# The last layer norm of a decoder layer: ScalarE normalises all blocks, VectorE only measures, and every group has its own small buffers

## The chip, the cores and the metric

One Trainium2 chip, and of it one core. The metric is the time on the device in microseconds for one execution of the whole kernel. Three executions of the kernel before took 1460.97 to 1463.3 us, with a median of 1461.67; a fourth was recorded by the hardware profiler, and its rows are the ones shown here.

## The reference

A decoder layer over x of shape (8, 512, 256), so 4096 tokens of 256 values, in float32. Each of three sublayers is added to its input and normalised:

```
def _layernorm(x, axis=-1, eps=1e-05):
    m = jnp.mean(x, axis=axis, keepdims=True)
    v = jnp.var(x, axis=axis, keepdims=True)
    return (x - m) / jnp.sqrt(v + eps)

x = _layernorm(x + attention(x))              # 16 heads, with a layer norm of its own inside
x = _layernorm(x + cross_attention(x, ctx_1024, phi))
x = _layernorm(x + mixture_of_experts(x))     # 8 experts, 2 chosen for each token, 256 -> 1024 -> 256
```

Only the last of these layer norms is touched: for each of the 4096 tokens the mean and the variance over 256 values, and then (x - mean) / sqrt(variance + 1e-5).

## The kernel before, in words

The kernel runs in three stages. In the first, a loop over 32 units of 128 tokens computes both attentions and the routing, in software-pipelined steps. It stores the input of the last sublayer, x, to the DRAM tensor `sums`, and scatters the tokens to the regions of their experts. In the second, a loop over 71 tiles of 128 tokens computes the experts (TensorE: lines 814 and 827, ScalarE: the gelu in line 944, VectorE: line 1205), and GpSimd adds each tile's result to the rows of `sums` with an indirect DMA (line 610), one at a time.

The third stage is the last layer norm. It starts when the last of these DMAs has landed (SP waits for the semaphore `s_fs`). The 4096 tokens are split into 8 groups (`GROUPS`) of 512 tokens; in a group each of the 128 partitions holds 4 tokens (`LAST`), and a "block" is one of these four, 128 partitions by 256 values. The tiles: `tot`, the sums as loaded, and `fout`, the output, both in `arena1`, with room for all 8 groups; and small tiles of two buffers each, used by groups in turn: `fst` (the statistics by bn_stats), `fmv` (mean and variance), `fve` (variance + eps), `frs` (the reciprocal root) and `fnb` (-mean times that).

What each engine does in this stage:

- SP (lines 513 to 520) issues the eight loads of `tot` at once, 512 KB each (line 515), then for each group waits for both halves (`s_ly`, `s_la`) and issues the store of 512 KB (line 519).
- VectorE (lines 1215 to 1238): for group g it waits for the load, and from group 2 on for `s_la` of group g-2, as the small buffers are used again. Then come four bn_stats (line 1222), four bn_aggr (line 1226) and the add of eps (line 1229). After that it turns to group g-1: it waits for `s_lr`, makes `fnb` (line 1233) and normalises the first two blocks with a tensor_scalar each (line 1236).
- GpSimd (line 617) computes `frs` = `fve` to the power -0.5, one instruction of 128x4 for each group.
- ScalarE (line 955) waits for `fnb` and normalises the other two blocks, each with one activation: Identity with `frs` as scale and `fnb` as bias.

The order of work on each engine is the order in the program, and engines wait for each other by semaphores. The kernel's functions that the diff touches, with the lines of the profile:

Of the kernel before, what the change touches and what calls it, by code (L numbers as in the profile page):

```python
# [5 lines left out]
F32 = mybir.dt.float32  # L6
# [5 lines left out]
ALU = mybir.AluOpType  # L12
# [3 lines left out]
P = 128  # L16
# [22 lines left out]
LAST = 4  # L39
GROUPS = T // (P * LAST)  # L40
# [53 lines left out]
def build_decoder(nc, a, out):  # L94

    ctx = ExitStack()
    with ctx:
        def sb(name, shape, dt):
            return ctx.enter_context(nc.sbuf_tensor("b_" + name, shape, dt))
# [4 lines left out]
        def sem(name):  # L104
            return ctx.enter_context(nc.semaphore("s_" + name))
# [13 lines left out]
        half = sb("half", [P, 1], F32)  # L119
# [14 lines left out]
        arenaf = sb("arenaf", [P, 2 * ET * FF], F32)  # L134
# [94 lines left out]
        yo = vx[:, 0:2 * E].rearrange("p (a e) -> p a e", a=2)  # L229
        tot = arena1[:, 0:GROUPS * LAST * E].rearrange("p (a e) -> p a e", e=E)  # L230
        fout = arena1[:, GROUPS * LAST * E:2 * GROUPS * LAST * E].rearrange("p (a e) -> p a e", e=E)
        fst = sb("fst", [P, 2, LAST, 6], F32)
        fmv = sb("fmv", [P, 2, LAST, 2], F32)
        fve = sb("fve", [P, 2, LAST], F32)
        frs = sb("frs", [P, 2, LAST], F32)
        fnb = sb("fnb", [P, 2, LAST], F32)


        pm = ps("pm", [P, 2, S], F32)
# [99 lines left out]
        s_ln = sem("last_ln_steps")  # L339
        s_nb = sem("last_bias")  # L340
        s_lr = sem("last_rstd")
        s_ly = sem("first_half_normalised")
        s_la = sem("second_half_normalised")
        s_out = sem("output_stored")


# [47 lines left out]
        def _(sp):  # L394
# [119 lines left out]
            for g in range(GROUPS):  # L514
                sp.dma_start(tot[:, g * LAST:(g + 1) * LAST, :], sums[g * LAST * P:(g + 1) * LAST * P, :].rearrange("(p a) e -> p a e", a=LAST)).then_inc(s_rl[g], 16)
            for g in range(GROUPS):
                sp.wait_ge(s_ly, g + 1)
                sp.wait_ge(s_la, g + 1)
                sp.dma_start(out[g * LAST * P:(g + 1) * LAST * P].rearrange("(p a) e -> p a e", a=LAST), fout[:, g * LAST:(g + 1) * LAST, :]).then_inc(s_out, 16)
            sp.wait_ge(s_out, 16 * GROUPS)  # L520
# [3 lines left out]
        def _(pool):  # L524
# [89 lines left out]

            for g in range(GROUPS):
                pool.wait_ge(s_ln, 3 * g + 3)
                pool.tensor_tensor(frs[:, g % 2, :], fve[:, g % 2, :], half[:].to_broadcast([P, LAST]), ALU.pow).then_inc(s_lr, 1)


        @block.tensor  # L620
# [214 lines left out]
        def _(act):  # L835
# [115 lines left out]

            for g in range(GROUPS):
                act.wait_ge(s_nb, g + 1)
                for u in range(LAST // 2, LAST):
                    last = act.activation(fout[:, g * LAST + u, :], tot[:, g * LAST + u, :], ACT.Identity,
                                          bias=fnb[:, g % 2, u:u + 1], scale=frs[:, g % 2, u:u + 1])
                last.then_inc(s_la, 1)


# [1 line left out]
        def _(dve):  # L961
# [252 lines left out]

            for g in range(GROUPS + 1):
                if g < GROUPS:
                    i = g % 2
                    dve.wait_ge(s_rl[g], 16)
                    if g >= 2:
                        dve.wait_ge(s_la, g - 1)  # L1220
                    for u in range(LAST):
                        last = dve.bn_stats(fst[:, i, u, :], tot[:, g * LAST + u, :])
                    last.then_inc(s_ln, 1)
                    dve.wait_ge(s_ln, 3 * g + 1)
                    for u in range(LAST):
                        last = dve.bn_aggr(fmv[:, i, u, :], fst[:, i, u, :])
                    last.then_inc(s_ln, 1)
                    dve.wait_ge(s_ln, 3 * g + 2)
                    dve.tensor_scalar(fve[:, i, :], fmv[:, i, :, 1], EPS, None, ALU.add).then_inc(s_ln, 1)
                if g > 0:  # L1230
                    g, i = g - 1, (g - 1) % 2
                    dve.wait_ge(s_lr, g + 1)
                    dve.scalar_tensor_tensor(out=fnb[:, i, :], in0=fmv[:, i, :, 0], scalar=-1.0, in1=frs[:, i, :],
                                             op0=ALU.mult, op1=ALU.mult).then_inc(s_nb, 1)
                    for u in range(LAST // 2):
                        last = dve.tensor_scalar(fout[:, g * LAST + u, :], tot[:, g * LAST + u, :], fmv[:, i, u, 0:1], frs[:, i, u:u + 1],
                                                 ALU.subtract, ALU.mult)
                    last.then_inc(s_ly, 1)
    return nc


# [50 lines left out]
```

## Time and profile before

| | us |
|---|---|
| median of 3 runs | 1461.67 (1460.97 to 1463.3) |
| the profiled execution, its own time | 1459.03 |
| its span in the profile | 1457.2 |
| from the first load of the last stage (1423.93) to the end | 33.27 |

The profile's times count from the start of the span. PE is TensorE's matmul and PEld its weight load, DVE is VectorE, ACT is ScalarE, POOL is GpSimd, SP is the engine that issues the plain DMAs. `b_` stands ahead of a tile's name in SBUF; `b_arena` is the tile in which both `tot` and `fout` lie. The numbers after L are lines of the kernel. In an order in time, "x4" means four instructions of the same line merged into one row.

### The profile page before, as it was taken

The numbers are of one execution on the slowest core, as the hardware profiler recorded it, in microseconds if no ns is written. First come the engines' busy times: TensorE is split into PE (matmuls) and PEld (weight loads), VectorE is DVE, ScalarE is ACT, GpSimd is POOL, SyncE is SP. The second block draws the span as 40 slices with busy tenths as digits, with TensorE's granted clock in tenths as the row PEclk, the third lists the DMA queues.
The fourth block names the chain that finished last, engine by engine and source line by source line (L and its number), as shares of the span: only waits on it lengthen the run. The fifth ranks groups of instructions, "written<-read, shape, count | busy, mean of one in ns | idle before, by whom it ended". The sixth has DMA issues, their size and how long they took to land.

```text
span 1457.2 us, 29023 instructions
## 1 busy us (share of the span) xinstructions
PE 1292.8 (89%) x8862; PEld 899.0 (62%) x8863; DVE 853.1 (59%) x2341; ACT 642.3 (44%) x1387; POOL 398.1 (27%) x431
## 2 busy tenths in 40 slices
PE   3689999999989999999998974999999999999990
PEld 1335454454545454454544444999999999999980
DVE  2577887878787887878787644333333333333325
ACT  0056555565656555565656641333333333333322
POOL 3012232323223231323222323322222222222222
PEclk8699999999999999999999986999999999999995
DMA  4243323222222323222221562222222222222216
GB/s 141 81 144 107 94 75 99 76 88 87 83 94 79 97 75 104 71 91 85 82 86 61 201 240 87 45 36 37 35 37 37 39 34 38 37 36 36 36 19 234
DMA packets 93309, 119.04 MB, mean 82 GB/s; under 512 B 29760, under 2 KB 68928, under 8 KB 91040
## 3 DMA queue, kind: packets, MB, share of 16 engines
q1 hardware_dynamic: 79440, 98.79, 21.0%
q0 software_dynamic: 13776, 19.09, 7.5%
q8 instruction: 49, 0.80, 0.2%
q14 instruction: 44, 0.36, 0.1%
HBM read 59.62 MB, written 31.93 MB: 63 GB/s over the span
## 4 chain that ended last, share of the span: by engine, by line
PE 77%; DVE 13%; issue 5%; ACT 1%; POOL 1%; DMA 1%; SPq 0%; DVEq 0%; POOLq 0%; ACTq 0%
PE p_pv L827 17%; PE p_pm L763 9%; PE p_pm L814 9%; PE p_pe L814 9%; PE p_pv L786 8%; DVE b_nmx L1133 6%; PE p_pz L639 5%; PE p_pz L740 4%; PE p_pz L693 4%; PE p_pz L732 2%; PE p_pz L671 2%; PE p_pz L679 2%; PE p_pz L686 1%; PE p_pv L712 1%; DVE b_arena L1019 1%
## 5 line engine op out<-in xcount | busy, mean ns | idle before, releaser
L926 ACT ACTIVATE b_arena<-p_pe 128x1024 f32<-128x1024 f32 x256 | 262.0, 1023 | 271.0 <-PE p_pe L768 263.7
L1133 DVE TENSOR_REDUCE b_nmx<-p_pm 128x2 f32<-128x1024 f32 x256 | 311.8, 1218 | 70.8 <-PE p_pm L763 70.6
L827 PE MATMUL p_pv<-b_arena,b_kx 128*128 x1136 | 256.8, 379 | 0.0
L763 PE MATMUL p_pm<-b_halves 32*128 32x512 f32 x1024 | 192.3, 451 | 71.2 <-DVE b_nmx L1133 37.6
L610 POOL DMA_INDIRECT sums<-b_vx,b_kept x71 | 143.3, 2018 | 357.7 <-DVE b_vx L1205 318.3
L827 PEld LDWEIGHTS p_pv<-b_arena,b_kx 128*128 128x128 f32 x1136 | 210.6, 190 | 25.6
L1205 DVE SCALAR_TENSOR_TENSOR b_vx<-p_pv,b_kept,b_bw 128x256 f32<-128x256 f32 x71 | 34.4, 484 | 307.7 <-PE p_pv L827 229.7
L768 PE MATMUL p_pe<-b_halves 32*128 32x512 f32 x1024 | 188.5, 444 | 1.4 <-ACT b_arena L926 1.2
L763 PEld LDWEIGHTS p_pm<-b_halves 32*128 32x128 f32 x1024 | 79.3, 187 | 149.6 <-DVE b_nmx L1133 78.7
L548 POOL TENSOR_TENSOR b_rs<-b_ve,b_half 128x1 f32<-128x1 f32 x96 | 61.2, 637 | 369.2 <-DVE b_ve L978 368.2
L944 ACT ACTIVATE b_kx<-p_pm,b_b 128x128 f32<-128x128 f32 x288 | 82.1, 368 | 173.6 <-PE p_pm L814 173.6
L944 ACT ACTIVATE b_kx<-p_pe,b_b 128x128 f32<-128x128 f32 x280 | 79.8, 368 | 170.4 <-PE p_pe L814 170.4
L814 PE MATMUL p_pm<-b_x1t,b_arenaf 128*128 128x128 f32 x1152 | 136.8, 278 | 0.0
L814 PEld LDWEIGHTS p_pm<-b_x1t,b_arenaf 128*128 128x128 f32 x1152 | 133.9, 195 | 0.1
L814 PE MATMUL p_pe<-b_x2t,b_arenaf 128*128 128x128 f32 x1120 | 130.8, 275 | 0.0
L786 PE MATMUL p_pv<-b_arena 128*17 128x512 f32 x1024 | 129.0, 599 | 0.0
L814 PEld LDWEIGHTS p_pe<-b_x2t,b_arenaf 128*128 128x128 f32 x1120 | 127.8, 192 | 0.0
L1187 DVE COPY b_arenaf<-b_arena 128x2048 f32 x71 | 87.1, 1227 | 40.1 <-issue 34.8
L584 POOL DMA_INDIRECT sorted_x<-b_pl,b_slot x64 | 65.2, 1019 | 100.4 <-DVE b_pl L1111 90.7
L768 PEld LDWEIGHTS p_pe<-b_halves 32*128 32x128 f32 x1024 | 76.8, 183 | 7.6 <-ACT b_arena L926 5.9
L639 PE MATMUL p_pz<-b_arena 128*128 128x512 f32 x128 | 71.1, 683 | 10.8 <-POOL b_before L541 10.8
L567 POOL TENSOR_TENSOR b_arena<-b_arena 128x512 fp32r<-128x512 f32 x32 | 41.5, 1298 | 139.5 <-ACT b_arena L868 139.5
(154 smaller groups left out, 1682.1 us busy)
## 6 DMA issues: line engine op xcount, KB each, us to landing
b_halves<-b_arena SPq DMA_DIRECT2D x128, 128.0 KB
b_arena<-in_w SPq DMA_DIRECT2D x16, 1024.0 KB, 6.2
b_xg<-sorted_x SPq DMA_DIRECT2D x71, 129.0 KB, 2.0
b_halves<-b_arena SPq DMA_DIRECT2D x32, 256.0 KB
b_phi<-in_phi SPq DMA_DIRECT2D x32, 256.0 KB, 2.9
values<-b_arena SPq DMA_DIRECT2D x32, 136.0 KB, 1.7
b_arena<-values SPq DMA_DIRECT2D x128, 34.0 KB, 1.9
b_arena<-in_xt SPq DMA_DIRECT2D x32, 128.0 KB, 2.4
```

The costliest lines, as they stand in the source:

```text
L584: pool.indirect_dma_start(sorted_x, bass.IndirectOffsetOnAxis(ap=slot[:, g, c:c + 1], axis=0), pl[:, g, c, :], None, bounds_check=NE * REG ...
L610: pool.indirect_dma_start(sums, bass.IndirectOffsetOnAxis(ap=kept[:, t.r, 1:2].bitcast(U32), axis=0), yo[:, t.r % 2, :], None, bounds_chec ...
L639: last = nc.tensor.matmul(pz[:, 0, :], xt[:, front.r, e, :], wqkv[:, e, 0:2 * E], start=e == 0, stop=e == ET - 1)
L763: done = nc.tensor.matmul(pm[:, i, :], q[peak.r][r, j * P:j * P + P], k[peak.r][r, :], start=first, stop=last)
L768: done = nc.tensor.matmul(pe_[:, i, :], k[soft.r][r, j * P:j * P + P], q[soft.r][r, :], start=first, stop=last)
L786: nc.tensor.matmul(osum[OW * h:OW * h + VW, :], vs[:, u.r, h, jj * VW:jj * VW + VW], prob[:, (jj * HEADS + h) * S:(jj * HEADS + h + 1) * S ...
L814: last = nc.tensor.matmul(hbank[:, c // 4, (c % 4) * P:(c % 4) * P + P], w1f[:, t.r % 2, e * FF + c * P:e * FF + c * P + P], xT[:, e, :], ...
L827: last = nc.tensor.matmul(pv[:, o.r % 2, 0:E], hidden[o.r % 2][:, c * P:c * P + P], arena2[:, bass.ds(expert * (FC * E) + c * E, E)], star ...
L926: act.activation(prob[:, c0:c0 + 2 * S], pe_[:, :, :].rearrange("p a s -> p (a s)"), ACT.Exp, scale=0.25).then_inc(s_exp, 1)
L944: last = act.activation(hidden[t.r % 2][:, c * P:c * P + P], (pm, pe_)[t.r % 2][:, c // 4, (c % 4) * P:(c % 4) * P + P], ACT.Gelu, bias=b1 ...
L1133: dve.tensor_reduce(nmx[:, peak.r % 2, c0:c0 + NJ + 1:NJ], pm[:, :, :], AX.X, ALU.max, negate=True).then_inc(s_red, 1)
L1187: dve.tensor_copy(w1f[:, n.r % 2, :], w1[:, bass.ds(expert * (ET * FF), ET * FF)]).then_inc(s_fw, 1)
```

## The change

In the last layer norm:

- The second half's line of ScalarE now covers all four blocks of each group, and VectorE's tensor_scalar are gone.
- The small tiles have one buffer for each of the 8 groups. They lie in `arenaf`, which held the experts' weights in the stage before, and the five small tiles of their own are gone.
- VectorE no longer waits for `s_la` ahead of bn_stats.
- SP waits for one semaphore ahead of each store.

```diff
-        fst = sb("fst", [P, 2, LAST, 6], F32)
-        fmv = sb("fmv", [P, 2, LAST, 2], F32)
-        fve = sb("fve", [P, 2, LAST], F32)
-        frs = sb("frs", [P, 2, LAST], F32)
-        fnb = sb("fnb", [P, 2, LAST], F32)
+        rest = [arenaf[:, 0:GROUPS * LAST * 6], arenaf[:, 1024:1024 + GROUPS * LAST * 2]]
+        fst, fmv = (t.rearrange("p (g a w) -> p g a w", g=GROUPS, a=LAST) for t in rest)
+        fve, frs, fnb = (arenaf[:, 2048 + 512 * n:2048 + 512 * n + GROUPS * LAST].rearrange("p (g a) -> p g a", g=GROUPS) for n in range(3))
...
-        s_ly = sem("first_half_normalised")
-        s_la = sem("second_half_normalised")
+        s_la = sem("rows_normalised")
...
             for g in range(GROUPS):
-                sp.wait_ge(s_ly, g + 1)
                 sp.wait_ge(s_la, g + 1)
...
-                pool.tensor_tensor(frs[:, g % 2, :], fve[:, g % 2, :], half[:].to_broadcast([P, LAST]), ALU.pow).then_inc(s_lr, 1)
+                pool.tensor_tensor(frs[:, g, :], fve[:, g, :], half[:].to_broadcast([P, LAST]), ALU.pow).then_inc(s_lr, 1)
...
                 act.wait_ge(s_nb, g + 1)
-                for u in range(LAST // 2, LAST):
+                for u in range(LAST):
                     last = act.activation(fout[:, g * LAST + u, :], tot[:, g * LAST + u, :], ACT.Identity,
-                                          bias=fnb[:, g % 2, u:u + 1], scale=frs[:, g % 2, u:u + 1])
+                                          bias=fnb[:, g, u:u + 1], scale=frs[:, g, u:u + 1])
                 last.then_inc(s_la, 1)
...
-                    i = g % 2
+                    i = g
                     dve.wait_ge(s_rl[g], 16)
-                    if g >= 2:
-                        dve.wait_ge(s_la, g - 1)
                     for u in range(LAST):
                         last = dve.bn_stats(fst[:, i, u, :], tot[:, g * LAST + u, :])
...
-                    g, i = g - 1, (g - 1) % 2
+                    g = i = g - 1
                     dve.wait_ge(s_lr, g + 1)
...
-                    for u in range(LAST // 2):
-                        last = dve.tensor_scalar(fout[:, g * LAST + u, :], tot[:, g * LAST + u, :], fmv[:, i, u, 0:1], frs[:, i, u:u + 1],
-                                                 ALU.subtract, ALU.mult)
-                    last.then_inc(s_ly, 1)
```

## Rows read from the trace of the kernel before

**Rows 1.** The page: the span, and each engine's busy time and instructions.
```profile
span 1457.2 us, 29023 instructions
...
PE 1292.8 (89%) x8862; PEld 899.0 (62%) x8863; DVE 853.1 (59%) x2341; ACT 642.3 (44%) x1387; POOL 398.1 (27%) x431
```

**Rows 2.** A stretch, its length; PE, PEld, DVE, ACT, POOL busy; clock; DMA share; GB/s.
```profile
1423.93:1457.20 33.27, 0.00 (x0) 0.00 (x0) 21.32 (x96) 8.72 (x16) 9.26 (x8) 0.50 0.65 252
```

**Rows 3.** The chain of waits in group 3: start, length, what.
```profile
1436.17 1.42 DVE b_fst L1222 x4
...
1438.29 1.10 ACT b_arena L955 x2
```

**Rows 4.** The waits behind 1424 us: who, for whom, total, times, longest.
```profile
DVE b_fst L1222 <- DMA b_arena<-sums: 9.4, 1, 9.4
DVE b_fst L1222 <- ACT b_arena L955: 3.5, 6, 0.6
```

**Rows 5.** Order in time, groups 0, 1, 6, 7: start, length, instruction [idle before].
```profile
1427.62 1.40 DVE L1222 BATCH_NORM_STATS2 b_fst<-b_arena 128x6 f32<-128x256 f32 x4 [9.37 <-DMA b_arena<-sums]
...
1429.47 0.17 DVE L1229 TENSOR_SCALAR b_fve<-b_fmv 128x4 f32<-128x4 f32 x1
1429.55 1.40 DVE L1222 BATCH_NORM_STATS2 b_fst<-b_arena 128x6 f32<-128x256 f32 x4
...
1431.66 1.09 ACT L955 ACTIVATE b_arena<-b_arena,b_fnb,b_frs 128x256 f32<-128x256 f32 x2 [19.63 <-DVE b_fnb L1233]
...
1446.11 1.41 DVE L1222 BATCH_NORM_STATS2 b_fst<-b_arena 128x6 f32<-128x256 f32 x4 [0.58 <-ACT b_arena L955]
...
1448.04 0.15 DVE L1233 SCALAR_TENSOR_TENSOR b_fnb<-b_fmv,b_frs 128x4 f32<-128x4 f32 x1
1448.11 0.73 DVE L1236 TENSOR_SCALAR b_arena<-b_arena,b_fmv,b_frs 128x256 f32<-128x256 f32 x2
...
1448.23 1.09 ACT L955 ACTIVATE b_arena<-b_arena,b_fnb,b_frs 128x256 f32<-128x256 f32 x2 [2.22 <-DVE b_fnb L1233]
1449.42 1.41 DVE L1222 BATCH_NORM_STATS2 b_fst<-b_arena 128x6 f32<-128x256 f32 x4 [0.58 <-ACT b_arena L955]
...
1452.73 0.16 DVE L1233 SCALAR_TENSOR_TENSOR b_fnb<-b_fmv,b_frs 128x4 f32<-128x4 f32 x1 [0.57 <-POOL b_frs L617]
...
1453.43 0.59 ACT L955 ACTIVATE b_arena<-b_arena,b_fnb,b_frs 128x256 f32<-128x256 f32 x1
1454.09 0.33 SPq L519 DMA_DIRECT2D out_x<-b_arena  x1
```

**Rows 6.** Groups of instructions: form, count, busy us, mean ns, idle before.
```profile
L907 ACT ACTIVATE b_arenaf<-b_arenaf,b_nmx 128x512 f32<-128x512 f32 x32 | 22.8, 713 | 7.6 <-DVE b_nmx L1046 7.6
...
L907 ACT ACTIVATION_READ_ACCUMULATOR b_arenaf<-b_arenaf,b_nmx 128x1 f32 x32 | 6.1, 191 | 0.0
...
L1236 DVE TENSOR_SCALAR b_arena<-b_arena,b_fmv,b_frs 128x256 f32<-128x256 f32 x16 | 5.8, 407 | 0.0
```

**Rows 7.** Single lines, 955 and 515: least, median, most; first and last start.
```profile
L955 ACT ACTIVATE b_arena<-b_arena,b_fnb,b_frs x16: 583/592/602, 1431.7 to 1453.4; 128x256 f32<-128x256 f32 x16
...
L515 SPq DMA_DIRECT2D b_arena<-sums x8: 331/438/496, 1423.9 to 1427.3; - x8
...
DMA to landing us min/median/max: 3.7/8.0/11.4
```

**Rows 8.** DMA issues: load 2, last store (KB each, us from issue to landing).
```profile
b_arena<-sums SPq DMA_DIRECT2D x1, 512.0 KB, 6.8
...
out_x<-b_arena SPq DMA_DIRECT2D x1, 512.0 KB, 2.7
```

**Rows 9.** Stretches, columns as in rows 2: loads and stores mixed; the last store.
```profile
1432.00:1434.00 2.00, 0.00 (x0) 0.00 (x0) 1.42 (x5) 0.75 (x2) 0.82 (x1) 0.50 1.04 418
1434.00:1436.00 2.00, 0.00 (x0) 0.00 (x0) 1.52 (x9) 1.02 (x2) 1.04 (x1) 0.50 0.95 328
...
1454.00:1456.00 2.00, 0.00 (x0) 0.00 (x0) 0.00 (x0) 0.02 (x1) 0.00 (x0) 0.50 0.97 389
```

## The prediction

> **What bounds the kernel now.** I read the page first: span 1457.2 us, TensorE busy in 89% of it [rows 1]. That share says nothing on the stage that changes, so the second view is the stretch behind 1423.93 us, where the first load of the last stage is issued: 33.27 us in which TensorE does nothing, VectorE works 21.32 us, ScalarE 8.72, GpSimd 9.26, and the DMA engines are at 65% [rows 2]. No engine is full there; something is serial. Every edit lies in this stretch: the first instruction that the diff touches is the first bn_stats, at 1427.62.
>
> The chain of waits tells what is serial [rows 3]. In each group it goes through VectorE's four bn_stats (1.42), its small steps, then two activations of ScalarE (1.10), and behind them the next group's bn_stats. So VectorE stands still while ScalarE normalises, and ScalarE stands still while VectorE measures. The table of waits confirms it: bn_stats waited for the activation 6 times, 3.5 us in all [rows 4]. The 6 are groups 2 to 7, those that wait for a free small buffer. For a load it waited once, for the first.
>
> The order in time gives the cadence [rows 5]. bn_stats of group 6 starts at 1446.11, of group 7 at 1449.42: 3.31 us. Its parts: bn_stats to fnb 1.93 (1446.11 to 1448.04), fnb to the activation 0.19 (to 1448.23), the pair of activations 1.09 (to 1449.32), the way back to VectorE 0.10. The last activation ends at 1453.43 + 0.59 = 1454.02, the last store is issued at 1454.09 and lands 2.7 later [rows 8]; 0.4 behind that the span is over. From the last activation to the end: 3.2 us.
>
> **The change part by part.**
>
> *The wait of bn_stats for s_la goes.* With a buffer for each group VectorE waits only for its load and, for fnb, for GpSimd. Its own work in a group was 1.93 to fnb, 0.07 to 0.08 from fnb to what follows (1448.04 to 1448.11), and the pair of tensor_scalar, 0.73 less the 0.08 by which an instruction overlaps the next (fve starts at 1429.47, runs 0.17, and bn_stats starts at 1429.55): 2.66 in all. The wait alone is worth 3.31 - 2.66 = 0.65 us per group.
>
> *Sixteen tensor_scalar go (5.8 us busy, 407 ns each) [rows 6].* The pair takes another 0.65 out of a group. VectorE's cadence becomes 1.93 + 0.08 = 2.01 us.
>
> *What is late next: the loads.* VectorE will ask for load 0 at 1427.62, load 1 at 1429.55, load 2 at 1431.55, and the others 2.01 apart, load 7 at 1441.6. The loads are issued from 1423.9 to 1427.3, 0.48 apart; load 2 lands 6.8 behind its issue, at 1424.9 + 6.8 = 1431.7, and load 7 lands 11.4 behind, at 1438.7 [rows 7, 8]. Load 2 costs up to 0.15; from there they land 1.4 apart, faster than VectorE asks. Stores are what could slow them, and the first store starts 1.0 later than now, behind four activations instead of two. I price the loads at 0.1: bn_stats of group 2 at 1431.6, of group 7 at 1431.6 + 5 x 2.01 = 1441.65, fnb of group 6 at 1443.6. Bounds 0 and 0.2.
>
> *GpSimd's pow.* It keeps its eight instructions. Where fnb waits for it, in the last group, it comes 1.46 behind the add of eps (which starts 1.85 behind bn_stats, as 1429.47 behind 1427.62; now 1449.42 + 1.85 = 1451.27, and fnb at 1452.73). In all other groups fnb is asked for 2.01 behind, so 0.55 is in hand. Were the cover gone, the 0.55 is what VectorE's cadence would lose before GpSimd showed. The last group: 1441.65 + 1.85 + 1.46 = 1444.96, and + 0.19 = 1445.15 for its first activation, if ScalarE is free.
>
> *Sixteen more activations.* Two in a row take 1.09 and one 0.59 [rows 5], so each further one adds 0.50, and four take 2.09. Another group can follow 2.00 behind if the overlap of 0.09 survives the semaphore between groups, 2.09 if not; a wait that is met already did not break it on VectorE (bn_stats of group 1 at 1429.55, above). So ScalarE and VectorE come out within 5% of each other, and ScalarE ends last, since it still has group 6 when fnb 7 is there. With the overlap: group 6 starts at 1443.6 + 0.19 = 1443.8, group 7 at 1445.8, end 1447.9. Without: from 1431.66 eight times 2.09, end 1448.4. I take 1448.1, nearer to the overlap that the rows show. It is 1454.0 now: gain 5.9 (5.6 to 6.1).
>
> Does an activation cost more with VectorE busy beside it all the time? The sixteen of now ran beside tensor_scalars on the same tile and spread only from 583 to 602 ns [rows 7]. Bounds for one in a row: 0.50 below, and above the 713 ns of the activation of 512 columns from SBUF [rows 6], twice the columns. I take 0.50, the row of the same form.
>
> At this point the Trainium skill speaks against the change. *ScalarE: Activation LUTs*, section "Rules for kernel authors", says that add and multiply belong on VectorE, not ScalarE, as it is faster there per element. The rows agree on the price (a pair is 0.73 on VectorE, 1.09 on ScalarE), and by that rule ScalarE would become this stage's bound. That is the first rival below.
>
> *The stores.* Eight of 512 KB, spaced 3.31 now, 2.0 then. Loads and stores are 16 x 524 KB = 8.39 MB. With both in flight the DMA moved 418 and 328 GB/s over 2 us each, with the last store alone 389 [rows 9]. At 328, from 1425 on, all bytes would be through by 1450.6. One store takes 0.524 MB / 389 = 1.35 us, less than 2.0, so the backlog behind the loads (stores 0 to 2 at 1438.7) gains 0.65 per group on the supply and is gone by about 1443. The last store, issued at 1448.2, finds an empty queue and takes its 2.7. Bounds: no less than 2.7, and 1.3 more if one store is still ahead of it.
>
> *Buffers, semaphore, code.* The new buffers lie in arenaf, which the experts have finished with by then, with the same shapes. SP waits for one semaphore instead of two, and the one left is that of the engine that ends last: nothing. The small tiles were the last to be allocated, so no other tile moves. None of the work of the first 1424 us is edited; I price it at 0.
>
> The sum: last activation ends at 1448.1, + 3.2 = span 1451.3 in place of 1457.2. The profiled execution took 1459.03, 1.83 over its span; so 1453.1 with the change. The median of the runs shown is 1461.67, 2.6 over the profiled one, and the forecast against it is 1461.67 - 5.9 = 1455.8.
>
> **The rivals.**
>
> *ScalarE becomes the bound by more than I allow.* It stands on 0.50 us per block. At 0.60, its time if nothing overlaps in a long row, the stage ends at 1431.66 + 32 x 0.60 = 1450.9: gain 3.1, time 1458.6. At the upper bound of 0.71 it ends at 1454.4 and nothing is gained: 1462.0. For it: all rows are of pairs with 2.2 us of rest between. Against: within the pair the second adds 0.50, and the spread is 19 ns. 7 in 100.
>
> *The stores queue up.* If loads and stores, now pressed together, ran at 290 GB/s, the bytes would end at 1425 + 28.9 = 1453.9 and the span at 1454.3: gain 2.9, time 1458.8. For it: the DMA was at 65% [rows 2] and gets the same work in less time. Against: 328 to 418 where it was pressed [rows 9]. 4 in 100.
>
> *It turns slower.* One mechanism: in a row of four, beside VectorE, each activation holds the engine as long as one with a second pass, 713 + 191 = 0.90 us (the exp and its accumulator read [rows 6]). The stage then ends at 1431.66 + 32 x 0.90 = 1460.5, 6.4 later: 1468.1. It decides from (1454.02 - 1431.66) / 32 = 0.70 per block on. No row of 256 columns is near. 2 in 100.
>
> *The change does not do what it says.* If loads were the real holdup and the wait for ScalarE stood only before them, bn_stats would stay 3.31 apart: 1461.7. Against it: one wait for a load [rows 4], and load 7 landed at 1438.7, 10.7 us before its bn_stats. 1 in 100.
>
> **How the numbers follow.** The forecast has 86 in 100: 1455.8, 1455.6 to 1456.1 by its terms, and about 1.5 more each way, as three runs of one kernel lie 2.3 apart. The range reaches to the first rival at 0.60 and nearly to the stores' delay: 1453.6 to 1458.6. About 0.2%, 2.9 us, is what a measurement of this kernel tells from no change; the forecast gain is 0.40%. Faster 0.89, same 0.08 (half of the first two rivals, and the spread), slower 0.03.
>
> **What would show it.** bn_stats 2.0 us apart from group 1 on, none behind an activation; four activations in 2.09, their groups 2.0 to 2.1 apart; fnb waiting for GpSimd in the last group only; the last store landing 2.7 behind its issue; and from the first bn_stats to the end of the last activation 20.5 us instead of 26.4. It is wrong if an activation in a row adds over 0.55, if bn_stats waits for loads 3 to 7 over 0.2 us, if stores of the last third take over 4 us to land, or if the stretch ahead of the first load differs by over 1 us.

## The result

| | us |
|---|---|
| kernel before, 4 runs | 1461.32 (1460.58 to 1463.3) |
| changed kernel, 4 runs | 1452.22 (1451.14 to 1457.11) |
| ratio, 95% interval | 0.9942 (0.9917 to 0.9967) |
| profiled execution before / after | 1459.03 / 1457.11 |
| its span before / after | 1457.2 / 1455.3 |

The change makes the kernel faster, by 9.1 us between the medians, 0.58% (0.33% to 0.83%). The forecast was 1455.8 with a range from 1453.6: the time lies 1.4 us below the range. The two profiled executions differ by only 1.9 us in their spans, less than the 5.9 that was forecast and the 9.1 between the medians, and the first thing to find out is why. The split of the span tells it (stretch, length, then PE, PEld, DVE, ACT, POOL busy, clock, DMA share, GB/s), of the changed kernel:

```profile
0.00:1428.83 1428.83, 1298.51 (x8862) 901.74 (x8863) 831.56 (x2245) 633.41 (x1371) 388.11 (x423) 0.97 0.28 77
1428.83:1455.30 26.47, 0.00 (x0) 0.00 (x0) 15.60 (x80) 16.02 (x32) 8.10 (x8) 0.50 0.81 317
```

The last stage takes 26.47 us where it took 33.27 [rows 2]: 6.8 us less. The stretch ahead of it, in which nothing was edited, took 1428.83 instead of 1423.93 us: 4.9 us more in this one execution. So there are two questions: why 6.8 and not 5.9 in the stage, and what moves the first 1425 us.

### The profile page after: what moved, and what is told of

It is laid out like the page before. It is cut to its first block, busy times and chain, and to the rows that moved or that the text cites. A ratio compares the mean times of both kernels' runs of the same rounds, so it can differ in the third digit from the quotient of the medians.

```text
span 1455.3 us, 29009 instructions
## 1 busy us (share of the span) xinstructions
PE 1298.5 (89%) x8862; PEld 901.7 (62%) x8863; DVE 847.2 (58%) x2325; ACT 649.4 (45%) x1403; POOL 396.2 (27%) x431
## 4 chain that ended last, share of the span: by engine, by line
PE 78%; DVE 13%; issue 5%; ACT 2%; DMA 1%; POOL 1%; SPq 0%; DVEq 0%; ACTq 0%; POOLq 0%
PE p_pv L823 17%; PE p_pm L759 10%; PE p_pm L810 9%; PE p_pe L810 9%; PE p_pv L782 8%; DVE b_nmx L1129 6%; PE p_pz L635 5%; PE p_pz L736 4%; PE p_pz L689 4%; PE p_pz L728 2%; PE p_pz L667 2%; PE p_pz L675 2%; PE p_pz L682 1%; PE p_pv L708 1%; PE p_pz L799 1%
```

## The profile after: the last stage

The order in time (start, length, instruction, idle before) of groups 0 to 3 and of the end:

```profile
1432.23 1.41 DVE L1216 BATCH_NORM_STATS2 b_arenaf<-b_arena 128x6 f32<-128x256 f32 x4 [8.88 <-DMA b_arena<-sums]
...
1434.17 1.40 DVE L1216 BATCH_NORM_STATS2 b_arenaf<-b_arena 128x6 f32<-128x256 f32 x4
...
1436.09 0.16 DVE L1227 SCALAR_TENSOR_TENSOR b_arenaf<-b_arenaf 128x4 f32<-128x4 f32 x1
1436.16 1.40 DVE L1216 BATCH_NORM_STATS2 b_arenaf<-b_arena 128x6 f32<-128x256 f32 x4
1436.26 1.01 POOL L613 TENSOR_TENSOR b_arenaf<-b_arenaf,b_half 128x4 f32<-128x4 f32 x1 [0.87 <-DVE b_arenaf L1223]
1436.28 16.02 ACT L951 ACTIVATE b_arena<-b_arena,b_arenaf 128x256 f32<-128x256 f32 x32 [19.14 <-DVE b_arenaf L1227]
...
1438.16 1.40 DVE L1216 BATCH_NORM_STATS2 b_arenaf<-b_arena 128x6 f32<-128x256 f32 x4
1438.26 1.01 POOL L613 TENSOR_TENSOR b_arenaf<-b_arenaf,b_half 128x4 f32<-128x4 f32 x1 [0.98 <-DVE b_arenaf L1223]
...
1446.00 0.17 DVE L1223 TENSOR_SCALAR b_arenaf<-b_arenaf 128x4 f32<-128x4 f32 x1
...
1446.15 1.40 DVE L1216 BATCH_NORM_STATS2 b_arenaf<-b_arena 128x6 f32<-128x256 f32 x4
...
1447.99 0.17 DVE L1223 TENSOR_SCALAR b_arenaf<-b_arenaf 128x4 f32<-128x4 f32 x1
1448.07 0.15 DVE L1227 SCALAR_TENSOR_TENSOR b_arenaf<-b_arenaf 128x4 f32<-128x4 f32 x1
...
1449.28 0.16 DVE L1227 SCALAR_TENSOR_TENSOR b_arenaf<-b_arenaf 128x4 f32<-128x4 f32 x1 [1.06 <-POOL b_arenaf L613]
```

Against [rows 5]: bn_stats, once 3.31 apart, is now 2.00 apart from 1434.17 on, and none of its rows carries an idle time before it but the first. ScalarE's 32 activations have become one row of 16.02 us: 0.50 each, with no gap between groups at all. fnb of the last group is there at 1449.28, but ScalarE works to 1452.30. It is ScalarE that ends last, as forecast.

The waits behind 1415 us (who, for whom, total, times, longest):

```profile
ACT b_arena L951 <- DVE b_arenaf L1227: 19.1, 1, 19.1
...
DVE b_arenaf L1216 <- DMA b_arena<-sums: 8.9, 1, 8.9
...
DVE b_arenaf L1227 <- POOL b_arenaf L613: 1.1, 1, 1.1
```

Beside [rows 4]: bn_stats waiting for the activation 6 times is gone; it waits for a load once, and fnb for GpSimd once, in the last group.

## The experiments

Ten experiments follow, with nine kernels, each timed in turns with the kernel before. The three sets of the table (e1 to e4, e5 to e8, e9 and e10) ran on three different chips, so a median is compared only with that of its own set. Each diff below shows the lines that matter; the lines that make the other engines fit are left out. "Stage" is the time from the issue of the first load of the last stage to the end of the span, in the profiled execution.

| kernel | median (lowest to highest) | ratio to before (95%) | stage |
|---|---|---|---|
| before, beside e1 to e4 (23 runs) | 1459.14 (1458.0 to 1463.53) | | 33.27 [rows 2] |
| e1 changed kernel | 1452.29 (1451.58 to 1456.88) | 0.9956 (0.9943 to 0.9968) | 26.56 |
| e2 no wait, halves kept | 1457.07 (1453.8 to 1459.39) | 0.9977 (0.9966 to 0.9989) | 29.20 |
| e3 all on ScalarE, two buffers | 1466.02 (1465.74 to 1470.57) | 1.0045 (1.0033 to 1.0058) | 40.49 |
| e4 place of buffers alone | 1459.73 (1457.86 to 1463.39) | 1.0005 (0.9994 to 1.0017) | 33.32 |
| before, beside e5 to e8 (17 runs) | 1460.8 (1458.59 to 1463.99) | | |
| e5 last group shared | 1453.76 (1451.31 to 1456.93) | 0.9956 (0.9944 to 0.9969) | 26.05 |
| e6 changed kernel, TensorE warm | 1454.11 (1451.56 to 1456.99) | 0.9964 (0.995 to 0.9978) | 26.62 |
| e7 before, TensorE warm | 1459.75 (1455.49 to 1463.85) | 0.9993 (0.9981 to 1.0005) | 33.09 |
| e8 shared and warm | 1453.27 (1450.66 to 1456.15) | 0.9953 (0.9941 to 0.9966) | 25.95 |
| before, beside e9 and e10 (11 runs) | 1459.46 (1457.75 to 1463.23) | | |
| e9 last two groups shared | 1451.65 (1450.11 to 1455.41) | 0.9946 (0.9931 to 0.996) | 25.15 |
| e10 changed kernel | 1451.85 (1451.16 to 1456.53) | 0.9958 (0.9942 to 0.9973) | 26.70 |

**The changed kernel once more.** No edit.

> The changed kernel once more, against the kernel before on the same chip. The last stage, from the first load's issue to the end of the span, went from 33.27 to 26.47 us in the two traces: 6.8 us. The medians differ by 9.1. Theory A: the stage is all that the change does, the rest is spread of the first 1425 us (TensorE's granted clock in the first 60 us and around 850 to 950 differed between the two traces, 4.9 us the other way), and more runs of both draw the gain toward 6.8 us (6 to 8). Rival B: the change also shortens something ahead of the last stage, and the gain stays at 9 us or more.

Measured: 6.85 us between the medians (1459.14 and 1452.29), and 7.6 in e10 beside other runs of before. Theory A agrees: more runs drew the gain from 9.1 toward the stage's 6.8. Most runs of either kernel lie in one of two groups, early or late, some 4.6 us apart, and with that goes the clock that TensorE was granted over the whole execution. Of the 23 runs of before, thirteen took 1458.0 to 1459.2 (clock 0.962), five 1462.5 to 1463.5 (0.956 to 0.957), and the other five lie between. Of the six in e1, four took 1451.6 to 1452.5 (0.964) and two 1456.3 and 1456.9 (0.959). Early against early: 1458.8 and 1452.0, 6.8 us. Late against late: 1463.3 and 1456.6, 6.7 us. The groups are not always so clear: beside e5 to e8, eight of the 17 runs of before took 1460.5 to 1461.4. The stage is steadier than the whole time: 33.09 to 33.32 us in three traces with the old order of waits (before, e4, e7), 26.47 to 26.70 in four of the changed kernel (after, e1, e6, e10).

**The wait alone.** Eight buffers in arenaf, VectorE keeps its half:

```diff
-                    i = g % 2
+                    i = g
                     dve.wait_ge(s_rl[g], 16)
-                    if g >= 2:
-                        dve.wait_ge(s_la, g - 1)
```

> One part alone: eight small buffers in arenaf and no wait of bn_stats for the activations, but VectorE keeps its tensor_scalar on half of the blocks. By the order in time of the kernel before, VectorE's cadence falls from 3.31 to 2.66 us and it becomes the bound; group 7's last activation ends at about 1450.1 on the clock of the trace before: gain 3.9 us. If the wait were the whole of the change's gain it would be 6.8. pow: 1.17 us if tensor_scalar beside it is what made it slow (it was 1.17 before, 1.01 after the change), 1.01 if the place of the buffers is.

The order in time of two groups:

```profile
1438.91 1.40 DVE L1218 BATCH_NORM_STATS2 b_arenaf<-b_arena 128x6 f32<-128x256 f32 x4
...
1440.90 0.73 DVE L1232 TENSOR_SCALAR b_arena<-b_arena,b_arenaf 128x256 f32<-128x256 f32 x2
1441.00 1.17 POOL L615 TENSOR_TENSOR b_arenaf<-b_arenaf,b_half 128x4 f32<-128x4 f32 x1 [1.47 <-DVE b_arenaf L1225]
1441.02 1.09 ACT L953 ACTIVATE b_arena<-b_arena,b_arenaf 128x256 f32<-128x256 f32 x2 [1.55 <-DVE b_arenaf L1229]
1441.55 1.40 DVE L1218 BATCH_NORM_STATS2 b_arenaf<-b_arena 128x6 f32<-128x256 f32 x4
```

bn_stats is 2.64 apart (2.66 expected), VectorE rests only in the last group, 0.57 us, and the stage is 29.20: 4.1 us off, 3.9 expected. The medians differ by only 2.1 since five of the eleven runs were late ones; its early runs (1453.8 to 1455.9) lie 3.8 below those of before. The missing 0.3 lies outside the span: the time of e2 is 2.1 to 2.2 us over its span in every run, where before has 1.7 to 1.8, and no run shows why. Taken away first, the wait is worth some 60% of the stage's gain, and moving the tensor_scalar behind it the rest.

**The move alone.** All four blocks on ScalarE, but two buffers and the wait for them:

```diff
                 act.wait_ge(s_nb, g + 1)
-                for u in range(LAST // 2, LAST):
+                for u in range(LAST):
```

> The other part alone: ScalarE normalises all blocks, but the small buffers stay two and bn_stats keeps its wait for the activation. Then the cycle is 1.93 (bn_stats to fnb) + 0.19 + 2.09 (four activations) + 0.10 = 4.31 us per group in place of 3.31, from group 2 on: five times 1.0 more, 1.0 for group 0 and 1.0 for the last group: 7 us slower than before (about 0.5%). If the change's gain came from moving work off VectorE by itself, this would be faster than before. pow 1.01 if the tensor_scalar beside it was what made it slow, 1.17 if the place of the buffers was.

```profile
1442.27 1.41 DVE L1221 BATCH_NORM_STATS2 b_fst<-b_arena 128x6 f32<-128x256 f32 x4 [2.21 <-ACT b_arena L954]
...
1444.37 1.01 POOL L616 TENSOR_TENSOR b_frs<-b_fve,b_half 128x4 f32<-128x4 f32 x1 [3.29 <-DVE b_fve L1228]
1444.39 2.07 ACT L954 ACTIVATE b_arena<-b_arena,b_fnb,b_frs 128x256 f32<-128x256 f32 x4 [2.22 <-DVE b_fnb L1232]
1446.57 1.40 DVE L1221 BATCH_NORM_STATS2 b_fst<-b_arena 128x6 f32<-128x256 f32 x4 [2.21 <-ACT b_arena L954]
```

The same view, one group of e3: 4.30 us between groups (4.31 expected), the idle times of VectorE and ScalarE 2.2 us each, one after the other. The stage takes 7.2 us more and the median 6.9. By itself the move makes the kernel slower, by 0.45%. The two parts of the change do not add up: the move alone costs 7 us, the buffers without the wait alone gain 4, and together they gain 6.8.

**The place alone.** Only the tiles' definition is the changed one, still with two buffers in turn.

> Nothing but the place of the small buffers: they lie in arenaf, still two in turn, with every wait and every instruction of the kernel before. Theory A: no difference (within 1 us), stage 33.2 us, pow 1.17. Rival B, that the layout is what made the medians differ by more than the stage: 2 us faster.

Ratio 1.0005, stage 33.32, pow 1.172 us in the median: nothing. The layout is out as a cause.

**The last group shared.** In the changed kernel, VectorE takes three blocks of group 7:

```diff
+                    if g == GROUPS - 1:
+                        for u in range(3):
+                            last = dve.tensor_scalar(fout[:, g * LAST + u, :], tot[:, g * LAST + u, :], fmv[:, i, u, 0:1], frs[:, i, u:u + 1],
+                                                     ALU.subtract, ALU.mult)
+                        last.then_inc(s_ly, 1)
```

> The changed kernel, but in the last group (7) VectorE, which has no more bn_stats to do, normalises three blocks after its fnb, and ScalarE only the fourth. In the trace after, fnb of group 7 starts at 1449.28, ScalarE is with group 6 until 1450.3 and ends group 7 at 1452.30. If ScalarE is what ends last (theory), its last block ends 3 x 0.50 us earlier, at 1450.8, and VectorE's three end at 1449.36 + 0.41 + 2 x 0.33 = 1450.4: the stage becomes 25.0 us instead of 26.5, 1.5 us off. Rival: the last store has to wait for the stores ahead of it, which come 2.0 us apart but at the end 0.5 apart; it needs 1.35 us of transfer, so 0.5 to 1.0 of the gain is lost.

The last two stores, in the order in time, and then their rows of DMA issues (KB each, us to landing):

```profile
1450.32 0.33 SPq L518 DMA_DIRECT2D out_x<-b_arena  x1
...
1450.86 0.33 SPq L518 DMA_DIRECT2D out_x<-b_arena  x1
```

```profile
out_x<-b_arena SPq DMA_DIRECT2D x1, 512.0 KB, 2.7
...
out_x<-b_arena SPq DMA_DIRECT2D x1, 512.0 KB, 3.4
```

The computation ends 18.6 us behind the first bn_stats instead of 20.1, the 1.5 expected. But the last store, issued 0.54 behind the one ahead, takes 3.4 us to land in place of 2.6, and the stage gets only 0.4 to 0.7 shorter (26.05 against 26.47 to 26.70). The rival was right. By an estimate from [rows 9], a store needs 1.35 us of transfer, so one issued 0.54 behind another waits 0.8, and 0.8 was lost. The ratios to before (0.9956 in e5 and in e1) can't tell this kernel from the changed one.

**TensorE kept at work in the first 26 us.** To see whether the early and late runs can be made alike, nine matmuls whose result nobody reads were added, in three kernels:

```diff
                     last.then_inc(s_pvv, 1)
+                    if front.first():
+                        for _ in range(9):
+                            nc.tensor.matmul(pe_[:, 0, :], xt[:, 0, 0, :], wqkv[:, 0, 0:2 * E], start=True, stop=True)
```

> The changed kernel with nine more matmuls of 128x512 (their result is never read, no output changes) behind the first projections, at about 16 us, where TensorE stands idle until 26 us. It tests what spreads the time ahead of the last stage. The first load of the last stage was issued at 1423.9 us in two traces (granted clock 0.84 between 30 and 40 us) and at 1428.0 to 1428.8 in four (0.50 there). Theory: the granted clock in the first 60 us makes the two kinds of runs. With TensorE busy until 26 us the clock there stays at its upper level more often, the stretch ahead of the last stage takes 1424 or less in all runs, and the median comes to 1451 or below with a spread of under 2 us. Rival: the extra work only delays (up to 3 us), or the clock falls just the same: 1452 to 1456 with the same two kinds of runs.

> The same nine matmuls in the kernel before. If they make all runs start alike, the difference of the medians of this kernel and of e6 is the last stage's alone: 6.8 us by theory, against 9.1 in the first medians. If the change did something ahead of the last stage, it is more.

> Both at once: the last group shared, and the nine matmuls. If the two are independent, its time is that of e6 less 1.5 us (1.0 to 1.5), the best of all.

The stretch from 20 to 30 us (columns as in [rows 2], the clock third from the end), in the changed kernel without the extra matmuls, in e6 and in e7:

```profile
20.00:30.00 10.00, 3.72 (x7) 1.70 (x8) 1.40 (x2) 0.00 (x0) 0.00 (x0) 0.50 0.38 119
```

```profile
20.00:30.00 10.00, 6.82 (x22) 2.63 (x21) 2.45 (x4) 0.00 (x0) 0.00 (x0) 1.00 0.39 119
```

```profile
20.00:30.00 10.00, 7.63 (x17) 3.15 (x16) 1.44 (x2) 0.00 (x0) 0.00 (x0) 0.81 0.38 119
```

The theory that this would make the runs alike fell. The extra matmuls did hold the granted clock at 0.81 to 1.00 from 20 to 30 us, where it was 0.50. But from 30 to 40 us it was 0.78 in e6 and 0.50 in e7 and e8, and both kinds of runs stayed: e6 has three from 1451.6 to 1452.3 and three from 1455.9 to 1457.0. The medians of e6 and e7 differ by 5.6, but with six and twelve runs of either kind that is no finer measure than the stage. e8's stage of 25.95 agrees with e5's 26.05.

**The last two groups shared.** VectorE takes two blocks of group 6 and two of group 7, ScalarE the others:

```diff
+                    if g >= GROUPS - 2:
+                        for u in range(LAST // 2):
+                            last = dve.tensor_scalar(fout[:, g * LAST + u, :], tot[:, g * LAST + u, :], fmv[:, i, u, 0:1], frs[:, i, u:u + 1],
+                                                     ALU.subtract, ALU.mult)
+                        last.then_inc(s_ly, 1)
```

> The changed kernel, with VectorE normalising two blocks of each of the last two groups, 6 and 7, and ScalarE the other two. For group 6 this falls into the 1.05 us in which VectorE waits for the last pow. On the clock of the trace after: ScalarE ends group 6 at 1449.35 and its store goes out there, a microsecond earlier; fnb of group 7 at 1449.3 to 1449.45 (pow runs beside tensor_scalar again: 1.17 us instead of 1.01, if that is what makes it slow), ScalarE's two blocks end at 1450.6, the last store is issued 1.2 behind the one ahead of it. Theory: what the run with only the last group shared lost to the stores (its last store took 3.4 us instead of 2.7, issued 0.5 behind the one ahead) mostly comes back: stage 25.1 us, against 26.05 there and 26.5 in the changed kernel. Rival: the last store is late whatever the order, since loads and stores of 8.39 MB are the bound by now: 26 us again.

> The changed kernel once more, beside e9 on the same chip. Stage 26.5 us, gain over the kernel before 6.8 us among runs that start alike. The comparison with e9: 1.4 us slower than that kernel by theory.

The end of e9 in the order in time:

```profile
1447.72 0.73 DVE L1234 TENSOR_SCALAR b_arena<-b_arena,b_arenaf 128x256 f32<-128x256 f32 x2
1447.82 1.17 POOL L616 TENSOR_TENSOR b_arenaf<-b_arenaf,b_half 128x4 f32<-128x4 f32 x1 [0.99 <-DVE b_arenaf L1226]
1449.02 0.17 DVE L1230 SCALAR_TENSOR_TENSOR b_arenaf<-b_arenaf 128x4 f32<-128x4 f32 x1 [0.57 <-POOL b_arenaf L616]
...
1449.22 1.09 ACT L954 ACTIVATE b_arena<-b_arena,b_arenaf 128x256 f32<-128x256 f32 x2 [0.30 <-DVE b_arenaf L1230]
```

The stage takes 25.15 us, as expected (25.1), and the last store, issued 1.38 behind the one ahead, lands 2.8 behind its issue, against 3.4 in e5. VectorE's pair for group 6 fits into the time in which it waited for pow. By its stage this is the best version, and its runs say the same where they lie in a group: the early ones take 1450.1 to 1450.3 (three) where the changed kernel beside it has 1451.2 to 1451.3 (three), the late ones 1455.4 where that has 1456.3 to 1456.5. The medians alone (1451.65 and 1451.85) would not show it.

## Why the prediction was right and wrong

**What bounds the stage, and the two parts.** Right: a ring of waits between VectorE and ScalarE. bn_stats 2.66 apart without the wait was measured as 2.64 (e2), 2.01 with the whole change as 2.00, and the ring of 4.31, worked out afterwards from the same terms for e3, as 4.30.

**ScalarE.** The mechanism was right, the term mis-sized. "I take 1448.1" put the end of the activations 20.5 us behind the first bn_stats; it is 20.07. The overlap between activations survives all seven semaphores, and 32 of them take 16.02 us. The outcome lies even below the end of the term that counted on the overlap (1447.9, so 20.3), because that end let ScalarE wait for VectorE in every group (the 0.1 of load 2, a cadence of 2.01, and 2.09 for the last four blocks), and it never waited behind its first. Size of the miss: 0.41 us.

**The loads.** Load 2 did not cost its 0.1. That the first bn_stats starts 3.40 us behind the load's issue instead of 3.69 was in no term: 0.29 us of the stage's gain. It shows no tie to the change: it was 3.46, 3.69, 3.55 and 3.70 in e1 to e4, 3.53 in e7 (the waits of before) and 3.56 in e10 (the changed kernel).

**The tail.** From the last activation to the end of the span 3.0 instead of 3.2. With SP waiting for one semaphore the last store goes out 0.03 behind the activation and not 0.07 (0.02 in e3, which also has one wait, 0.07 in e2, which has two); it lands in 2.6 instead of 2.7. The step "nothing" for SP's wait was short by some hundredths, the whole tail by 0.2. The three together (0.41, 0.29, 0.2) are the 0.9 us between 5.9 and 6.8.

**The step that failed by most** is the one from the profiled execution to the median: "The median of the runs shown is 1461.67, 2.6 over the profiled one, and the forecast against it is 1461.67 - 5.9 = 1455.8". It took three runs of before as its usual time. In 51 later runs of it, in three sets, the medians were 1459.14, 1460.8 and 1459.46, and the profiled execution of 1459.03 was an ordinary early one. The prediction's other sum, 1453.1 for the changed kernel from the profiled execution, went without this step, and the measured time lies 0.9 below it, which is the stage's 0.9. With 1459.14 and 6.8 the changed kernel comes to 1452.3, and 1452.22 was measured. Of the 3.6 us between forecast and time, 0.9 are the stage, 2.5 this baseline, and 0.2 remain. The last two figures depend on the set: with its median of 1460.8 they would be 0.9 and 1.8. None of the first four runs of before was an early one (the lowest is 1460.58), while three of the four of the changed kernel were (1451.14 to 1452.65); read so, that mixture and not the change lies between the stage's 6.8 and the 9.1. Whether it came by chance or by the chip is not shown. The allowance of 1.5 us each way was too small for it, too: the 23 runs of before beside e1 to e4 lie up to 5.5 us apart.

**A sign of being wrong that came true.** The prediction said that it is wrong if the stretch ahead of the first load differs by over 1 us, and priced that stretch at 0. It differed by 4.9. The zero was right for the change and the sign too narrow for the spread: that load is issued at 1423.93, 1423.88 (e4) and 1428.91 (e7, with the extra matmuls) in kernels with the waits of before, and at 1428.83, 1428.44 (e1) and 1422.80 (e10) in the changed one.

**The stores.** Right for this change: the last store lands in 2.6, so no store ahead of it holds it up. The doubt was well placed, one step further on: with stores 0.5 us apart (e5) it lands in 3.4.

**The rule of the Trainium skill** (*ScalarE: Activation LUTs*, "Rules for kernel authors": adds and multiplies on VectorE) held as to the price: a pair takes 0.73 on VectorE and 1.09 on ScalarE. The bound that the prediction drew from it came too: ScalarE ends last. But the kernel is faster with the work on the dearer engine, since VectorE has 2.0 us of measuring in each group besides and ScalarE has nothing else. e9 shows where the rule wins again: at the end, when VectorE has nothing left to measure.

**GpSimd.** "In all other groups 0.55 is in hand" was low. fnb of group 6 starts 2.07 behind its add of eps (1448.07 and 1446.00), where the prediction had 2.01, and in group 7, where it waits for GpSimd, it comes 1.29 behind (1449.28 and 1447.99), where the prediction had 1.46. So 0.78 is in hand. Most of the difference is that pow became quicker, see below.

## What to carry to other kernels

Where two engines wait for each other in a ring, taking work off one of them and adding it to the other lengthens the ring unless the wait goes with it: here the move alone cost 7 us, the buffers alone gave 4, both together 6.8. Balance such a stage by its cadence (2.00 on VectorE, 2.00 on ScalarE), then look at its last group, where the engines' loads are different, and at the spacing of the last two transfers. And before a gain is subtracted from a median, compare the median with the profiled execution: here three runs stood 2.6 us above it, nearly half of the gain that was forecast, and more runs would have shown it.

## What the runs showed of the hardware

**GpSimd is slower with a pair of tensor_scalar beside it.** The same pow on 128x4 (line, operation, count: least, median, most ns) in e4, where VectorE normalises half, and in e3, where it does not:

```profile
L615 POOL TENSOR_TENSOR b_arenaf<-b_arenaf,b_half x8: 1047/1172/1178, 1429.7 to 1451.5; 128x4 f32<-128x4 f32 x8
```

```profile
L616 POOL TENSOR_TENSOR b_frs<-b_fve,b_half x8: 1007/1008/1047, 1433.9 to 1461.5; 128x4 f32<-128x4 f32 x8
```

It is 1.17 us with the tensor_scalar and 1.01 without, in either place of the buffers; in e9 it is 1.17 only in the last group, where a pair of tensor_scalar runs beside it again. The activation that starts with it is not the cause: in e3 pow starts at 1444.37 and the activations at 1444.39, and it takes 1.01. The 0.16 us are on the path only in the last group. The Trainium skill says in *SBUF — State Buffer*, section "SBUF: two separate sides", that these two engines share a pair of ports, that a VectorE instruction in a mode of two ports takes it as an exclusive lock, as does one with two inputs in SBUF against a GpSimd instruction that reads SBUF, and that the other engine is then blocked fully. No row shows whether this tensor_scalar, with one tile and two scalars per partition as inputs, is such an instruction. If it is, the trace shows less than a full block: in e2 pow starts at 1441.00, while the pair runs until 1441.63, and it loses 0.16, not 0.63. If it is not, the trace shows a delay without the lock. What costs the 0.16 stays open.

**The first 90 us do not take the same time in every execution.** The stretch from 30 to 40 us (columns as above), of the changed kernel in the first profiled execution, and in e10:

```profile
30.00:40.00 10.00, 8.67 (x26) 4.45 (x24) 5.51 (x8) 1.29 (x3) 1.29 (x1) 0.50 0.16 56
```

```profile
30.00:40.00 10.00, 6.76 (x34) 3.33 (x32) 7.16 (x9) 1.31 (x3) 1.29 (x1) 0.84 0.24 69
```

The program is the same, instruction for instruction. At a granted clock of 0.50 (1.2 GHz) throughout, TensorE gets 26 matmuls started in the 10 us, at 0.84 it gets 34. The second load of x into `xin` is issued at 91.1 us in the one and at 85.0 in the other, and the first load of the last stage at 1428.83 and 1422.80: a difference of 6.0 us, all of it there by 91 us. The four traces with the clock at 0.78 to 0.84 in this stretch (before, e4, e6, e10) have the first load of the last stage at 1422.8 to 1423.9; the eight at 0.50 have it at 1426.7 to 1428.9. TensorE idles from 16 to 26 us ahead of it in all of them but e6 to e8, as in the changed kernel:

```profile
26.28 1.22 PE L759 MATMUL p_pm<-b_halves 32*128 32x512 f32 x4 [10.05 <-DMA b_halves<-b_arena]
```

Keeping it at work there did not make the executions alike. The two kinds part earlier, and it shows in the nine traces without extra matmuls. In the three early ones (before, e4, e10) the four matmuls behind the first projection take 1.03 to 1.34 us, the clock falls to 0.50 between 17 and 19 us, and it is back at 1.00 from 34 to 36. In the six late ones the same four take 1.73 to 1.91 us, the clock falls between 19 and 20, and it is still 0.50 from 36 to 38. So the clock and the time go together, but what decides which of the two an execution gets is not settled by these runs.
